# Attention and a routed feed-forward in one kernel: exponentials three units behind the maxima, the row maxima split and turned at once, score matmuls over 93 and 96 rows, experts placed behind unit 21 with their first transfers issued ahead

## The diff under test

The exponentials follow the maxima at a distance of three units instead of four, and the experts still begin in step 25. The three stages of splitting the maxima are done in a row at the start of an even step, and turning and copying them moves from the end of the step to behind its second exponential. The rows of the maxima move from 72-74 to 93-95; rows 72 to 92 are zeros on both sides, so the score matmuls run over 93 and 96 rows, and the query slots are cleared once from row 64 (six by ScalarE, two by VectorE). The writes of the queries to DRAM are issued one step later. SyncE reads the experts' numbers and issues the first weights in step 22 and the first sorted rows at the head of step 24, ahead of the load of the maxima; TensorE reads one word before the experts are needed in blocks 1, 9, 17, 25 and 33 instead of all five ahead. GpSimd fills and scatters the token rows one copy at a time, and the routing's steps on VectorE are spread differently over steps 5 to 10.

```diff
--- before.py
+++ after.py
@@ -29,7 +29,7 @@
 KROWS = 9 * DK
-KALL = KROWS + 3
+KALL, KTOP = 96, 93
 QS = 8
@@ -46,7 +46,7 @@
 KEY_BANKS = ((0, 4), (4, 8), (12, 4), (16, 8), (24, 8))
-EXPERTS_AT = 21
+EXPERTS_AT = 22
 LATE = 8
@@ -65,7 +65,7 @@
 
-    return max(w - 4, -1)
+    return max(w - 3, -1)
 
@@ -82,6 +82,8 @@
         items += [("onT", (u - 3) // 2)]
+    if w % 2 == 0 and 2 <= w <= UNITS:
+        items += [("mT", w // 2 - 1)]
     items += exps[2]
@@ -100,8 +102,6 @@
         items += [("keys", LATE_KEYS_AT.index(w) + 3)]
-    if w % 2 == 0 and 2 <= w <= UNITS:
-        items += [("mT", w // 2 - 1)]
     return items + exps[7]
@@ -167,6 +167,7 @@
         kvg = sb("kvg", [P, TILES, 24])
+        s_k = kvg[:, :, :].rearrange("p t c -> p (t c)")[:, 0:2 * D]
         k_rows = w1_st[:, :, :].rearrange("p a c -> p (a c)").bitcast(BF16)[:, 0:TILES * KALL].rearrange("p (t c) -> p t c", c=KALL)
...
@@ -276,9 +277,9 @@
 
-        def packed_experts(eng):
-
-            return [eng.value_load(eid_i[0:1, i:i + 1], min_val=0, max_val=8 ** 8 - 1) for i in range(WORDS)]
+        def packed_experts(eng, i):
+
+            return eng.value_load(eid_i[0:1, i:i + 1], min_val=0, max_val=8 ** 8 - 1)
 
@@ -317,13 +318,17 @@
                     sp.wait_ge(m["exp_ps"], CH * (u - QS + 1))
+                if u < 2:
+                    sp.wait_ge(m["qz_in"], u + 1)
+                elif u < QS:
+                    sp.wait_ge(m["qa_in"], u - 1)
                 src = q_dram[u // 2:u // 2 + 1].rearrange("a i (d h) s -> (a i d) (h s)", d=DK)
...
                 sp.wait_ge(m["mT_sb"], b + 1)
-                sp.dma_start(qs[KROWS:KALL, 2 * b % QS:2 * b % QS + 2, :], m_T[:, b % 2, :]).then_inc(m_in[b % 2], 16)
+                sp.dma_start(qs[KTOP:KALL, 2 * b % QS:2 * b % QS + 2, :], m_T[:, b % 2, :]).then_inc(m_in[b % 2], 16)
 
@@ -371,12 +376,14 @@
 
-            def first_blocks():
+            def first_weights():
                 sp.wait_ge(m["route_ok"], 1)
                 sp.wait_ge(m["b1_ok"], 2)
-                words.extend(packed_experts(sp))
+                words.extend(packed_experts(sp, i) for i in range(WORDS))
                 for i in range(W_SLOTS):
                     load_weights(i)
+
+            def first_rows():
                 sp.wait_ge(m["scat"], 16 * TOPK * TILES)
@@ -405,10 +412,12 @@
                         load_y(i)
-                if 1 <= w < 7:
-                    write_q(w + 2)
-                if w % 2 == 0 and 4 <= w <= UNITS:
+                if w == EXPERTS_W - 1:
+                    first_rows()
+                if w % 2 == 0 and 2 <= w <= UNITS:
                     load_m(w // 2 - 1)
+                if 2 <= w < 8:
+                    write_q(w + 1)
                 if w in (2, 3):
@@ -424,8 +433,8 @@
                     sp.dma_start(w2_sb[:, :], w2).then_inc(m["w2_in"], 16)
-                if w == EXPERTS_W - 1:
-                    first_blocks()
+                if w == EXPERTS_W - 3:
+                    first_weights()
                 for b in range(B):
@@ -458,7 +467,8 @@
             gp.tensor_copy(ident_b[:, :], ident[:, :]).then_inc(m["ident_ok"], 1)
-            gp.memset(k_rows[:, :, KROWS:KALL], 1.0).then_inc(m["krow_in"], 1)
+            gp.memset(k_rows[:, :, KROWS:KTOP], 0.0)
+            gp.memset(k_rows[:, :, KTOP:KALL], 1.0).then_inc(m["krow_in"], 1)
             link(gp.memset(v_all[:, :, :], 0.0))
@@ -523,32 +533,31 @@
 
-            def fill_row(t):
-
-                gp.tensor_tensor(rows[:, t, :, 0:D], replicated(xn_all[:, t, :], TOPK, 1),
-                                 replicated(rms[:, t:t + 1], TOPK, 1).to_broadcast([P, TOPK, D]), ALU.mult
+            def fill_row(t, k):
+
+                gp.tensor_tensor(rows[:, t, k, 0:D], xn_all[:, t, :], rms[:, t:t + 1].to_broadcast([P, D]), ALU.mult
                                  ).then_inc(m["row_ok"], 1)
 
-            def scatter(t):
-                pool.wait_ge(m["row_ok"], t + 1)
-                for k in range(TOPK):
-                    gp.indirect_dma_start(out=sorted_dram, out_offset=bass.IndirectOffsetOnAxis(ap=pos_i[:, t, k:k + 1], axis=0),
-                                          in_=rows[:, t, k, :], in_offset=None).then_inc(m["scat"], 16)
+            def scatter(t, k):
+                pool.wait_ge(m["row_ok"], TOPK * t + k + 1)
+                gp.indirect_dma_start(out=sorted_dram, out_offset=bass.IndirectOffsetOnAxis(ap=pos_i[:, t, k:k + 1], axis=0),
+                                      in_=rows[:, t, k, :], in_offset=None).then_inc(m["scat"], 16)
 
...
             pool.wait_ge(m["kv_sb"], len(CHUNKS))
-            fill_row(0)
-            fill_row(1)
+            for k in range(TOPK):
+                fill_row(0, k)
             places()
...
             for t in range(TILES):
-                scatter(t)
-                if t + 2 < TILES:
-                    fill_row(t + 2)
+                for k in range(TOPK):
+                    scatter(t, k)
+                    if t + 1 < TILES:
+                        fill_row(t + 1, k)
 
...
@@ -654,8 +663,15 @@
 
+            def clear_queries(u):
+
+                sc.activation(qs[64:KALL, u, :].bitcast(F32), replicated(ones_f[64:KALL, 0:1], UCOLS // 2, 1), ACT.Copy,
+                              scale=0.0).then_inc(m["qa_in"], 1)
+
             act.wait_ge(m["pool_c"], 1)
             sc.activation(root1[:, :], ones_f[:, 0:1], ACT.Sqrt)
+            clear_queries(2)
+            clear_queries(3)
             deviation(0)
@@ -664,9 +680,11 @@
             evac_kv(0)
+            clear_queries(4)
             evac_q(1)
...
             norm(2)
+            clear_queries(5)
             evac_xT(2)
@@ -679,6 +697,8 @@
             deviation(5)
+            clear_queries(6)
+            clear_queries(7)
 
@@ -694,9 +714,6 @@
                 sc.activation(m_T[:, b % 2, :], ps[0:6 * HU, bank, 0:S // 2].bitcast(BF16), ACT.Copy).then_inc(m["mT_sb"], 1)
-                if b == 0:
-                    act.wait_ge(m["mT_sb"], 1)
-                    act.dma_start(qs[KROWS:KALL, 0:2, :], m_T[:, 0, :]).then_inc(m_in[0], 16)
 
@@ -742,11 +759,11 @@
                     deviation(w + 5)
-                if w == 3:
-                    late_roots()
                 exps(u, 0, 2)
...
                     evac_onT((u - 3) // 2)
+                if w % 2 == 0 and 2 <= w <= UNITS:
+                    evac_mT(w // 2 - 1)
                 exps(u, 2, 3)
@@ -760,6 +777,8 @@
                     norm(w + 5)
+                if w == 2:
+                    late_roots()
                 if turned:
@@ -770,8 +789,6 @@
                     evac_keys(LATE_KEYS_AT.index(w) + 3)
-                if w % 2 == 0 and 2 <= w <= UNITS:
-                    evac_mT(w // 2 - 1)
                 exps(u, 7, 8)
@@ -895,8 +912,8 @@
                     at = (4 * (r % 2) + i) * S + st * P
-                    last = te.matmul(ps[:, 3 + 2 * (n % 2) + i // 2, (i % 2) * S:(i % 2 + 1) * S], qs[0:KROWS, u % QS, at:at + P],
-                                     k_stack[0:KROWS, b * S:(b + 1) * S], start=True, stop=True)
+                    last = te.matmul(ps[:, 3 + 2 * (n % 2) + i // 2, (i % 2) * S:(i % 2 + 1) * S], qs[0:KTOP, u % QS, at:at + P],
+                                     k_stack[0:KTOP, b * S:(b + 1) * S], start=True, stop=True)
                 last.then_inc(m["max_ps"], 1)
@@ -990,6 +1007,8 @@
                     values(u - 1, 0)
+                if w % 2 == 0 and 2 <= w <= UNITS:
+                    turn_m(w // 2 - 1)
                 scores_exp(u, 2)
@@ -1019,8 +1038,6 @@
                     turn_keys(LATE_KEYS_AT.index(w) + 3)
-                if w % 2 == 0 and 2 <= w <= UNITS:
-                    turn_m(w // 2 - 1)
                 scores_exp(u, 7)
@@ -1033,7 +1050,8 @@
                     pe.wait_ge(m["w2_in"], 16)
-                    words.extend(packed_experts(pe))
+                if q >= 1 and q % 8 == 1 and q // 8 < WORDS:
+                    words.append(packed_experts(pe, q // 8))
                 if 0 <= q < BLOCKS:
@@ -1144,6 +1162,8 @@
 
+            for u in range(2):
+                ve.memset(qs[64:KALL, u, :].bitcast(F32), 0.0).then_inc(m["qz_in"], 1)
             statistics(0)
@@ -1355,8 +1375,9 @@
                 for r in range(4):
-                    if w % 2 == 0 and 2 <= w <= UNITS and r < 3:
-                        split_m(w // 2 - 1, r)
+                    if w % 2 == 0 and 2 <= w <= UNITS and r == 0:
+                        for stage in range(3):
+                            split_m(w // 2 - 1, stage)
                     if w < UNITS:
@@ -1377,13 +1398,13 @@
                         key_rows(2)
-                    if w == ROUTE_AT or w == ROUTE_AT + 1 and r < 2 or w == ROUTE_AT + 2 and r < 2:
+                    if w == ROUTE_AT and r < 2 or w == ROUTE_AT + 1 or w == ROUTE_AT + 2 and r < 2:
                         route(0, 2)
-                    if w == RANK_AT and r == 2:
+                    if w == RANK_AT + 1 and r < 2:
```

(14 more changed lines are left out.)

## What the kernel has to compute

```python
# x: (16, 256, 128); 16 heads of 8, one key and value head for all; 8 experts, 2 per token
xn = layernorm(x)
q = (xn @ w_q.T).reshape(16, 256, 16, 8); k = xn @ w_k.T; v = xn @ w_v.T      # k, v: 8 columns
a = softmax(einsum("bshd,btd->bhst", q, k) * scale)
s = einsum("bhst,btd->bshd", a, v).reshape(16, 256, 128) @ w_out.T
t = rmsnorm(xn) * norm_scale
top_v, top_i = top_k(t @ gate_w + gate_b, 2); p = softmax(top_v)
# for both experts of a token: swiglu(t @ mlp1_w[e] + mlp1_b[e]) @ mlp2_w[e] + mlp2_b[e], weighted by p
out = x + s * silu(xn + moe(t))
```

## Where the time went without the edit

| what | before |
| --- | --- |
| measured, median of 3 | 444.95 us |
| the profiled execution | 432.63 us, its span 430.9 us |
| busy: PE / DVE / ACT / POOL | 88% / 69% / 64% / 60% |
| mean granted TensorE clock | 0.93 |
| chain that ended last | PE 66%, DVE 15%, ACT 8% |
| row maxima, line 1334, DVE | 128 of 1.213 us, 155.0 us |
| exponentials, line 738, ACT | 256 of 0.598 us, 142.0 us |
| last scatter of the token rows, line 535 | issued at 201.59 us, 0.96 us long |
| last attention matmul before the experts | begins at 212.36 us |
| five register reads by SyncE, line 281 | between 213.96 and 217.18 us |

### Profiler output for the unedited kernel

One profiled execution on the slowest core, in us unless ns is written; L12 is line 12 of the kernel. 1 busy time (PEld: TensorE's weight loads), 2 busy tenths in 40 slices (PEclk: granted clock), 3 DMA queues, 4 the chain that ended last, 5 costly groups with the idle time before them and its releaser, 6 DMA issues.

```text
span 430.9 us, 7809 instructions
## 1 busy us (share of the span) xinstructions
PE 379.5 (88%) x2375; PEld 235.9 (55%) x2375; DVE 296.2 (69%) x557; ACT 275.2 (64%) x609; POOL 258.6 (60%) x384
## 2 busy tenths in 40 slices
PE   1778899898999999999718999999999989999994
PEld 1655564333444444454306999899988854444221
DVE  5779768968998787877703666666666547888532
ACT  2753467555868786786604666666666568887892
POOL 5353059035888888886000687778778781487980
PEclk9986559879999999999956999999999999999997
DMA  6321339441222523222152566776866514535211
GB/s 173 97 86 58 117 125 323 176 168 54 73 100 74 166 85 111 94 91 90 43 135 69 160 194 202 213 194 192 231 180 172 155 51 132 148 110 148 65 40 46
DMA packets 51309, 55.39 MB, mean 129 GB/s; under 512 B 11747, under 2 KB 40291, under 8 KB 51142
## 3 DMA queue, kind: packets, MB, share of 16 engines
q1 hardware_dynamic: 46099, 45.42, 35.2%
q0 software_dynamic: 4544, 9.38, 6.2%
q10 hardware_dynamic: 627, 0.10, 0.1%
HBM read 34.46 MB, written 19.95 MB: 126 GB/s over the span
## 4 chain that ended last, share of the span: by engine, by line
PE 66%; DVE 15%; ACT 8%; issue 4%; DMA 3%; SPq 2%; POOL 1%; ACTq 0%; DVEq 0%; POOLq 0%
PE ps L1046 15%; PE ps L911 13%; PE ps L883 11%; PE ps L898 10%; DVE neg L1334 7%; PE ps L1069 7%; ACT probs L738 3%; PE ps L860 2%; PE ps L1055 2%; PE ps L958 2%; PE ps L938 1%; PE ps L869 1%; PE ps L947 1%; ACT xn_all L624 1%; PE ps L845 1%
## 5 line engine op out<-in xcount | busy, mean ns | idle before, releaser
L1334 DVE TENSOR_REDUCE neg<-ps 128x4 f32<-128x1024 f32 x128 | 155.0, 1213 | 44.6 <-PE ps L898 44.6
L738 ACT ACTIVATE probs<-ps 128x512 f32<-128x512 f32 x256 | 142.0, 598 | 40.0 <-PE ps L883 36.9
L559 POOL DMA_INDIRECT y_dram<-early,xs x78 | 76.5, 981 | 61.7 <-ACT early L808 39.3
L883 PE MATMUL ps<-qs,k_stack 75*128 75x512 bf16 x256 | 92.4, 388 | 5.9 <-ACT probs L738 3.2
L898 PE MATMUL ps<-k_stack,qs 72*128 72x256 bf16 x512 | 82.9, 287 | 4.8 <-DVE neg L1334 4.2
L1046 PE MATMUL ps<-early,w_st 128*128 128x256 f32 x312 | 77.9, 395 | 2.9 <-ACT early L801 2.0
L1408 DVE TENSOR_SCALAR early<-ps,b_st 128x256 f32<-128x256 f32 x78 | 34.2, 480 | 57.8 <-PE ps L1046 41.9
L535 POOL DMA_INDIRECT sorted_dram<-rows,pos_i x64 | 63.1, 986 | 15.7 <-issue 10.1
L911 PE MATMUL ps<-probs,v_all 128*32 128x512 f32 x512 | 69.8, 619 | 0.0
L883 PEld LDWEIGHTS ps<-qs,k_stack 75*128 75x128 bf16 x256 | 24.6, 97 | 75.8 <-ACT probs L738 52.5
L898 PEld LDWEIGHTS ps<-k_stack,qs 72*128 72x128 bf16 x512 | 51.1, 102 | 26.6 <-issue 6.3
(11 more groups left out here) (150 smaller groups left out, 409.6 us busy)
## 6 DMA issues: line engine op xcount, KB each, us to landing
w_st<-in_w SPq DMA_DIRECT2D x39, 256.0 KB
qs<-q_dram SPq DMA_DIRECT2D x32, 288.0 KB
sorted_dram<-s_b SPq DMA_DIRECT2D x10, 520.0 KB, 4.7
xs<-sorted_dram SPq DMA_DIRECT2D x39, 130.0 KB, 2.9
early<-y_dram SPq DMA_DIRECT2D x16, 256.0 KB, 5.7
q_dram<-early SPq DMA_DIRECT2D x16, 192.0 KB, 5.9
rows<-in_x SPq DMA_DIRECT2D x8, 256.0 KB
out<-rows SPq DMA_DIRECT2D x16, 128.0 KB, 2.0
```

Of the source, the lines that this page charges most:

```text
L559: gp.indirect_dma_start(out=y_dram, out_offset=bass.IndirectOffsetOnAxis(ap=at[:, t, :], axis=0), in_=ys[:, r, t, :], in_offset=None).then ...
L738: sc.activation(probs[:, u % 2, k, :], ps[:, bank, :], ACT.Exp).then_inc(m["exp_ok"], 1)
L883: te.matmul(ps[:, bank, :], k_stack[0:KALL, at:at + P], qs[0:KALL, u % QS, j * 512:(j + 1) * 512], start=True, stop=True).then_inc(m["exp_ ...
L1334: ve.tensor_reduce(neg[:, b % 2, st, h:h + 4], ps[:, 3 + 2 * (n % 2):5 + 2 * (n % 2), :].rearrange("p a (e t) -> p (a e) t", e=2), AX, ALU ...
```

## Timing with the edit

Slower: a run takes 4.9% more time than it did.

The kernel after takes 458.57 us, the median of 10 runs (456.74 to 460.14); the kernel before, run beside it, 441.33 us (433.43 to 459.01, 10 runs). The ratio is 1.0488, with a 95% interval of 1.0437 to 1.0539. Times in this document are medians of all runs, while the ratios and their intervals compare fast runs alone, those within 1.5% of their kernel's fastest (for the kernel before here a median of 437.43 us, so a loss of 21.1 us instead of 17.2). The prediction was 432 us.

A forecast was written before the change was run, and what follows sets the result against it. TensorE was taken to bound the steady part, so gains come from its idle or low-clock time: 10 + 3 + 2.5 - 3 = 12.5 us less than 444.95, predicting 432 us, 8 times in 10 between 419 and 441.

The forecast's parts named there:

- the shorter distance: Steps with maxima alone (4.9 us) and exponentials alone (5.5 us) become one of 7.1 us: 2.5 us gained.
- The bunched splits: Splits of the row maxima done in a row: 1 us lost, counted together with clearing the query slots.
- the clears: Clearing the query slots: 1 us lost, counted together with the splits done in a row.
- The seam: Before the experts, TensorE's 11.6 us wait for the first sorted rows shrinks to about 1.5 us: 10 us gained.
- 3 us of clock won back: After the pause before the experts, TensorE's 0.77 clock for 20 us lost 4.6 us; 3 us regained.
- TensorE's register reads: Five reads that now stop TensorE's queue inside the experts: about 2 us lost.
- Wide rows: Score matmuls over 93 and 96 rows instead of 72 and 75: none longer, as length goes by columns.
- The feared way to the other side: Later query writes delay GpSimd's splits and early steps over 15 us, scatters end too late: about 455 us; slower by over 2%: 0.05.
- the last scatter: GpSimd's token-row scatters, before the experts, may end some 3 us later, which the wait there still holds.

The follow-up runs named there:

- the seam part alone: Kernel before, with experts' words and first weights issued in step 22, first sorted rows heading step 24, TensorE's words read inside the experts: 433.19 us, ratio 0.9854.

## Review

### Why the prediction was wrong

**The main cause.** Moving the exponentials from four units behind the maxima to three left TensorE waiting for the row maxima themselves. They go from the last reduction of a batch through split, turn, copy and a DMA into the rows beside the queries before the exponential matmuls can start. At distance three those matmuls come as little as 6.37 us behind that reduction if nothing holds them; where TensorE waited the way took 7.15 us or more, 10.1 us in the worst step of the steady part, 12.8 us behind the experts and 20.9 us at the start. TensorE stood idle for this one DMA for 27.6 us in the changed kernel. With distance three kept, but the exponential matmuls reading nothing of the maxima, the kernel took 437.67 us instead of 458.57: the dependence costs 20.9 us. The measured loss is 17.2 us by the medians (458.57 - 441.33) and 4.9% by the ratio; without the dependence 1.1% is left (1.0043 to 1.018). So it is the greater part of the loss.

**The step that failed.** The prediction said that the shorter distance merges a step with maxima alone and a step with exponentials alone into one full step, 2.5 us gained. That sum counted work only. It never set the latency of the chain from maxima to exponentials against the length of the distance, although the trace before had both: a last reduction, a load issued 6 us later and landed 2 us after that, and the exponential matmul 12 to 13 us behind the reduction. Eight to nine of those 12 to 13 us were used; with a step of about 7 us taken away some 6 us are left, and the prediction had no term for that. In place of the 2.5 us gained, the dependence cost 20.9 us.

**Why the way was longer than those parts.** The changed kernel had shortened the part before the DMA, from 6.1 to 2.5 us. But the load now came right behind a query load of 288 KB in SyncE's queue, and its 48 small packets went only when the 72 large ones had gone: landing took 3.5 us after the issue at 120.72 us, 3.3 us behind that of the query load, and 6.5 us after the one at 167.89, 1.1 us behind it. Before, 2 us were usual; one load there, issued at 158.67 us 1.1 us behind a query load, also took 6.3 us, and at distance four only 0.8 us of idle time stood ahead of its matmul. At the start of the kernel four query loads stood ahead of it, and that one wait was 11.0 us. Behind the experts SyncE stood at the reload of the experts' results until 380.22 us with the maxima ready since 374.7: 6.3 us. With the load issued ahead of the others, and the first one on ScalarE's queue, distance three still in place, the waits for it fell from 27.6 to 5.3 us and the kernel took 444.99 us (4 runs), and the way was 5.3 us (112.26 to 117.59 us), inside the 6.4 us that distance three leaves. On the queue the Trainium skill says, in "DMA: Bandwidth & Descriptors", section "Queues, rings and completion order", that on each DMA engine "descriptors are consumed in ring order"; by that a small load's turn comes behind what the queue was given before on the engines that both use. This case's trace agrees: large packets to 123.52 us, the small ones from 123.82. The queue as a whole was not blocked: of the 768 packets of two query writes issued at 43.28 us, behind the first load of maxima, 624 (13 in 16) were through by 48.31 us, while the four query loads went on to 57.12 us and the semaphore of the maxima's load was full at 58.18. Whether a query load spread over more engines would have let the maxima through was not tried.

**The bunched splits, counted with the clears at 1 us.** Mis-sized. With distance four put back alone the kernel took 446.84 us; with the splits, the turn and its copy, and the place of the query writes in SyncE's queue put back as well, 435.52 us. So at distance four the early splits and turn cost 11.3 us, the order of the query writes included, which was not tried by itself. TensorE works in order and stood 13.1 us at the turn for VectorE's four splits. They take 0.17 to 0.19 us each at 372.44 us of the changed kernel, where GpSimd only scatters and sets memory, but 0.65 to 0.76 us each behind the experts, where each ends together with a GpSimd tensor operation. The Trainium skill states, in "SBUF — State Buffer", section "Who interferes with whom", that a VectorE instruction with two SBUF inputs contends with a GpSimd instruction that reads SBUF; the trace agrees for the three subtractions among the four splits. The first split, a cast with one input, was as slow (0.71 us), which that sentence does not cover. At distance three, without the dependence, the same move gave no gain (440.35 against 437.67 us), since it also delays the seam; how much of the 458.57 us belongs to the early turn stays open.

**The seam, 10 us gained and 3 us of clock won back.** The wait was right: 11.6 us fell to 1.8 us. The clock came back as counted: it was 0.77 for the 20 us from 225 us before, and 0.91 for the 20 us from 235 us after, 2.8 us. But the seam and the experts together gave only 6.0 us. From the first block's matmuls to the last block's took 121.6 us instead of 117.6, with TensorE's waits for the load of the biases up from 0.9 to 5.1 us. What lengthened these was not tried; the seam part alone in the kernel before took 117.0 us there. The 2 us counted for TensorE's register reads are not shown: of the blocks with a read, 8 and 24 took 3.60 and 3.70 us, but 16 took the usual 2.95, block 30, without a read, took 3.70 as well, and the trace puts the idle time behind 8, 24 and 30 down to the biases. And the seam part alone, in the kernel before, left a wait of 7.2 us and gained 1.5% (0.9854, 0.9717 to 0.9991), since SyncE reaches the first weights late when it has to wait for the late turn of step 22.

**Wide rows.** Right: the matmuls took 285 and 395 ns over 93 and 96 rows and 287 and 388 ns over 72 and 75. With distance and splits put back and the wide rows kept, the kernel was level with the one before (1.0009, 0.9955 to 1.0062).

**The feared way to the other side** (later query writes hold up the splits of the queries and the scatters end behind the seam, for about 455 us) did not come; that 458.57 us lies near that number is chance. GpSimd did wait longer for those writes, 42.6 us against 26.9 between 20 and 120 us, and the last scatter was issued 13.7 us later than before and not some 3 us, at 215.33 us, but still 20 us ahead of the first sorted block's turn at 235.93 us.

### What to carry to other kernels

Before a pipeline is shortened by a stage, put the whole latency of the carried value, DMA landing and semaphore included, beside the time that the remaining distance leaves; work saved at the two ends (a few microseconds) is small against a wait in every second step. A small load on which the busiest engine depends goes ahead of the bulk loads in its queue, or on another queue (here both were done together). And moving an operation early in an in-order engine's queue makes the engine wait for its input: the producer has to be moved early first, where nothing contends with it.

### What the runs showed of the hardware that was not expected

A 24 KB load landed 2 us after its issue on a free queue (130.07 to 131.94 us with the maxima's load issued first) and 3.5 to 6.5 us after it behind one 288 KB load; behind four of them, the matmul that waited for it started 15.8 us after its issue. Its semaphore was full 0.7 to 1.1 us after its last packet (133.03 to 133.76 us before, 124.23 to 125.28 us after). Transfers issued behind it could be through before it: 624 packets by 48.31 us, while its semaphore was full at 58.18. VectorE's operations on 128x32 elements took 0.17 to 0.19 us beside scatters and memsets of GpSimd and 0.65 to 0.76 us beside an unbroken row of GpSimd's tensor operations, each ending within 0.1 us of one of those.
